# Attention with routing: VectorE's routing work in pieces between its other work, row scales on GpSimd

## The chip, the cores and the metric

The kernel runs on one core of a Trainium2 chip. The metric is device time in microseconds, of which three runs were made. A profiled execution gives the trace. Below, TensorE (PE) multiplies matrices, VectorE (DVE) and ScalarE (ACT) work element by element, GpSimd (POOL) does so too and issues the indirect transfers, and SyncE (SP) issues most other transfers.

## The reference

An input of 64 channels by 128 by 128 positions goes through a layer of attention and then a mixture of experts with two of eight experts for each token.

```python
x = x + conv(ln_c(x))              # attention, then projection
t = to_tokens(x)                   # 8192 tokens of 128 numbers
t = t + ffn(ln_t(t))               # mixture of experts

def conv(pair_rep):                # C_Z=64, H=W=128, 4 heads of 32
    x = (pair_rep - mu) * rsqrt(var + EPS) * ln_w + ln_b     # over all elements
    scores = einsum('bhcij,bhcik->bhijk', q, k) * scale + bias
    a = softmax(scores)
    o = g * einsum('bhijk,bhcik->bhcij', a, v)               # g = sigmoid(...)
    return einsum('oc,bcij->boij', wrep_w, o) + wrep_b

def ffn(x):                        # D=128, H=512, E=8
    top_w, top_i = top_k(x @ Wg + bg, 2)
    w_dense = sum(one_hot(top_i) * softmax(top_w))
    for e in range(E):
        out = out + w_dense[:, e] * (gelu(x @ W1[e] + b1[e]) @ W2[e] + b2[e])
```

The operation ln_c normalises each row of 128 positions over its last axis, and ln_t does the same with each token; a token here is a row of 128 numbers after the first residual.

## The kernel before

**Start.** The input xt lies as 128 partitions by 64 rows of 128. It is loaded in four chunks of 16 rows, half by SP and half by ScalarE's queue (load_half, line 519), and behind it ln_w in four chunks and then ln_b in four chunks. VectorE takes row statistics of two chunks, computes their row scales (row_scales, line 498: a chain of 18 linked instructions with a reciprocal root) and goes on to the other two. ScalarE normalises the rows with them. VectorE then copies and splits the projection weights (lines 923 to 937), computes the scale over all elements, and per chunk multiplies by ln_w (line 945) and adds ln_b in two halves (line 951). TensorE waits for those halves and computes the attention bias with two small matmuls for each of the 64 rows (line 1283).

**Attention.** Each of 32 units covers four rows of the attention. The work is pipelined over steps s = 0 to 34; in step s every engine runs its own list (the functions called step), which handles unit s, s-1, s-2 and s-3 at once. VectorE's step begins at line 1015: logits (line 991), low parts of the probabilities (978) and of v (972), the residual of unit s-3 (1013), normalisation of unit s-2 (1003, 1004). GpSimd gates (684), takes low parts of x (672) and issues scatters (700). Each engine's list is a queue in order: whoever waits holds all behind.

**Routing inside attention.** Once rows of x are finished, tokens are prepared for the experts while attention goes on. The 64 token groups of 128 come in batches of 16, 12, 12 and 24; the first three are handled within the steps. A plan (line 441) says in which step what happens for a batch: statistics per group of four (VectorE), row scales of the batch (VectorE, end of step 11, 17 and 23), normalisation of a group (GpSimd, the steps after), transposes and gate logits (TensorE), the pick of two experts (VectorE, four pieces, two at the end of each of two steps), ranks (TensorE), positions (VectorE, end of the step of the ranks: 19, 24 and 30). The token rows are then scattered to memory by GpSimd, one indirect transfer for 128 rows: the first choices, and after second_choice (line 1139, VectorE, which waits until all first choices of the batch have landed) the second ones. The plan of scatters (line 462) gives up to 5 a step, 8 from step 32 on. Second choices are set up at the end of steps 25, 32 and 34.

**After attention** VectorE works through a long linked chain (from line 1181): scales of the expert weights, the fourth batch, and its tables. Then 78 tiles of 256 rows go through the experts.

Of the kernel before, what the change touches and what calls it, by code (L numbers as in the profile page):

```python
# [25 lines left out]
P = 128  # L26
# [42 lines left out]
def build(nc, x, ln_w, ln_b, wq, wk, wv, wb, wg_w, wg_b, wrep_w, wrep_b, Wg, bg, W1, b1, W2, b2, out):  # L69
# [3 lines left out]
    D = HC // NH  # L73
# [25 lines left out]
    with ExitStack() as ctx:  # L99
# [26 lines left out]
        rstd2 = sb("rstd2", [P, HALF])  # L126
        gtmp = sb("gtmp", [P, 8])
# [95 lines left out]
        turned = sba("turned", [P, 1])  # L223
# [60 lines left out]
        wrep_reordered = sem("wrep_reordered")  # L284
        weights_ready = sem("weights_ready")
# [31 lines left out]
        rows_scaled = sem("rows_scaled")  # L317
        xn_ready = sem("xn_ready")
# [122 lines left out]
        def plan():  # L441

            stats, scale, rows_at, turns, gates, picks, ranks, second = ({} for _ in range(8))
# [13 lines left out]
            return stats, scale, rows_at, turns, gates, picks, ranks  # L457

        stats_at, scale_at, rows_at, turns_at, gates_at, picks_at, ranks_at = plan()
        rank_step = {b: s for s, b in ranks_at.items()}  # L460

        def scatter_plan():
# [20 lines left out]
        def meta_count(b, k):  # L483

            order = sorted([(rank_step[c], 0, c) for c in range(3)] + [(s, 1, c) for s in second_at for c in second_at[s]])
            return order.index(next(o for o in order if o[1] == k and o[2] == b)) + 1
# [31 lines left out]

        def load_half(engine, f):
# [14 lines left out]
            for c in range(CH):  # L534
                engine.dma_start(lnb_at[c][k], lbv[f, :, chunk(c), :]).then_inc(lnb_in[c], 16)
# [96 lines left out]
        def _(pool):  # L632
# [29 lines left out]
            chain.link(nc.gpsimd.memset(blank[:], 0.0))  # L662
            last = nc.gpsimd.iota(pad_place[:], [[TILE, 2 * PADS], [P, 2]], base=2 * TOKENS, channel_multiplier=1)
            last.then_inc(const_ready, 1)

# [22 lines left out]
            def normal_rows(g):  # L688

                pool.wait_ge(rows_scaled, sum(1 for c in scale_at if c < {g_: t for t, g_ in rows_at.items()}[g]))  # L690
# [3 lines left out]
                last.then_inc(xn_ready, 1)  # L694

# [7 lines left out]
            def step(s, p):  # L703
# [7 lines left out]
                if s in rows_at:  # L711
# [31 lines left out]
        def _(act):  # L743
# [5 lines left out]
            chain.link(nc.scalar.activation(square_junk[:, 0:C], wraw[:, 2, 0, :], ACT.Square, accum_out=sums[:, 0:1]))  # L749
            for c in range(CH):  # L750
                act.wait_ge(rows_ready, c // 2 + 1)
# [155 lines left out]
        def _(dve):  # L907
            chain = Chain(dve, dve_step)

            for b in range(2):  # L910
                for c in (2 * b, 2 * b + 1):
# [3 lines left out]
                k = slice(2 * b * CR, 2 * (b + 1) * CR)  # L915
# [7 lines left out]
            dve.wait_ge(const_ready, 1)  # L923
            dve.wait_ge(w_in, 13 * 16)
            lo = slice(B2_ROWS - 1, B2_ROWS)
            for row in (slice(0, 1), lo):
                chain.link(nc.vector.tensor_copy(bg_f[row], bgrow[row]))
            chain.link(nc.vector.tensor_copy(bg_parts[:], bg_f))
            chain.link(nc.vector.tensor_tensor(bg_parts[lo], bg_f[lo], bg_parts[lo], ALU.subtract))
            chain.link(nc.vector.tensor_copy(ones_r[:], ones[:]))  # L930
            dve.wait_ge(w_transposed, 1)
            chain.link(nc.vector.tensor_copy(w4[:], PT[0][:].rearrange("p (n c) -> p n c", n=4)))
# [598 lines left out]
```

## Time and profile before

| | us |
|---|---|
| median of three runs (lowest to highest) | 892.4 (892.28 to 893.3) |
| the profiled execution | 893.86 |
| its span, from the first to the last instruction | 892.1 |
| TensorE busy | 678.9 |
| VectorE busy | 650.2 |
| ScalarE busy | 615.4 |
| GpSimd busy | 403.7 |
[...]

Busy time is an engine's own; a share is a mean over stages with different limits. A row of the timeline gives the start from the beginning of the span, the time taken, the engine, the line, the operation with what it writes and reads, how many were merged, and in brackets the idle time before it and what ended it. DVE in such a row stands for VectorE, and so on.

### The profile page before, as it was taken

What the parts mean: (1) busy time and instruction counts of PE and PEld (TensorE: products, weight loads), DVE (VectorE), ACT (ScalarE), POOL (GpSimd) and SP (SyncE); (2) the same over time, 40 slices, a digit from 0 to 9 for tenths busy, and PEclk for the clock granted to TensorE, in tenths of its full rate; (3) what the DMA queues carried; (4) which work ended last, traced back from release to release, by engine and by line L of the source; (5) the groups of instructions that cost most, each with busy time, mean ns of one, the idle gap of its engine ahead of it and who ended that gap; (6) DMA issues with size and microseconds to landing.
All of it is one profiled execution on the core that took longest, in us unless ns stands there. A gap on an engine that the chain in (4) does not pass through costs nothing.

```text
span 892.1 us, 23091 instructions
## 1 busy us (share of the span) xinstructions
PE 678.9 (76%) x7161; PEld 552.3 (62%) x7162; DVE 650.2 (73%) x2360; ACT 615.4 (69%) x1548; POOL 403.7 (45%) x469
## 2 busy tenths in 40 slices
PE   0079888887996879578977636299888888999980
PEld 0078777775775667457755425278766766888870
DVE  2983688887778777776677584778676766899974
ACT  0862999996996769568876652078766776888870
POOL 4000122223433256346553760047777777566661
PEclk9999999998998889779988755599999999999995
DMA  9959500000000000000000132113323323435457
GB/s 204 252 122 209 65 3 2 3 1 2 2 2 2 1 16 32 4 13 23 29 25 17 45 90 55 44 48 83 89 80 84 88 81 95 147 87 155 151 159 257
DMA packets 65926, 63.98 MB, mean 72 GB/s; under 512 B 21159, under 2 KB 57065, under 8 KB 64299
## 3 DMA queue, kind: packets, MB, share of 16 engines
q1 hardware_dynamic: 54170, 34.90, 16.7%
q0 software_dynamic: 9152, 18.76, 6.3%
q10 hardware_dynamic: 2512, 9.18, 3.9%
q8 instruction: 48, 0.79, 0.4%
q14 instruction: 44, 0.35, 0.1%
HBM read 35.88 MB, written 26.93 MB: 70 GB/s over the span
## 4 chain that ended last, share of the span: by engine, by line
PE 48%; DVE 19%; POOL 9%; issue 8%; ACT 8%; DMA 6%; SPq 1%; ACTq 0%; POOLq 0%; DVEq 0%
PE PT L1500 8%; POOL expert_out L728 5%; PE PT L1338 5%; DMA shared<-in_L_conv_ln_b 4%; PE B L1368 4%; ACT L L801 4%; PE S L1326 4%; POOL routed L700 4%; PE B L1283 3%; PE S L1483 3%; DVE pl L978 3%; PE S L1485 3%; PE S L1484 3%; PE A L1295 2%; DVE xt L1013 2%
## 5 line engine op out<-in xcount | busy, mean ns | idle before, releaser
L728 POOL DMA_INDIRECT expert_out<-yo,rows_all x156 | 156.2, 1001 | 88.4 <-ACT yo L895 52.2
L887 ACT ACTIVATE hf<-S,b_sb,inv_hscale 128x256 f32<-128x256 f32 x312 | 150.8, 563 | 47.2 <-PE S L1485 46.4
L801 ACT ACTIVATE L<-L,lmin 128x128 f32<-128x128 f32 x512 | 159.3, 392 | 0.4
L700 POOL DMA_INDIRECT routed<-pay,pos x128 | 124.4, 972 | 70.7 <-issue 34.4
L991 DVE CUSTOM_DVE_ANT_0 L<-S,biasN 128x128 f32<-128x128 f32 x512 | 117.2, 284 | 15.4 <-issue 13.7
L684 POOL TENSOR_TENSOR og<-on,rden 128x256 f32<-128x256 f32 x64 | 39.2, 615 | 191.2 <-DVE on L1004 129.9
L1236 DVE SCALAR_TENSOR_TENSOR hl<-hf,hscale,hh 128x512 f16<-128x512 f32 x156 | 117.7, 755 | 5.5
L1234 DVE TENSOR_SCALAR hh<-hf,hscale 128x512 f16<-128x512 f32 x156 | 77.4, 496 | 54.9 <-ACT hf L887 54.9
L1483 PE MATMUL S<-fx_h,w_h 128*128 128x256 f16 x312 | 86.2, 276 | 12.5 <-issue 11.5
L796 ACT ACTIVATE ph<-PT 128x512 f16<-128x512 f32 x128 | 75.9, 595 | 25.4 <-PE B L1355 17.0
L1338 PE MATMUL PT<-identity,L 128*128 128x128 f32 x512 | 81.9, 297 | 12.4 <-ACT L L801 12.4
L672 POOL TENSOR_TENSOR xs<-x,xs 64x512 fp32r<-64x512 f32 x32 | 41.3, 1290 | 105.7 <-ACT xs L777 68.6
L978 DVE TENSOR_TENSOR pl<-PT,ph 128x512 f16<-128x512 f32 x128 | 84.1, 683 | 6.3 <-ACT ph L796 6.0
L1500 PE MATMUL PT<-w_h,hh 128*128 x624 | 86.5, 220 | 2.1 <-DVE hl L1236 2.1
L1484 PE MATMUL S<-fx_l,w_h 128*128 128x256 f16 x312 | 85.9, 275 | 0.0
L1485 PE MATMUL S<-fx_h,w_l 128*128 128x256 f16 x312 | 85.9, 275 | 0.0
L1500 PE MATMUL PT<-w_l,hh 128*128 x624 | 85.8, 219 | 0.0
L1500 PE MATMUL PT<-w_h,hl 128*128 x624 | 85.7, 219 | 0.0
L1326 PE MATMUL S<-qk_all 32*128 32x128 f32 x1024 | 78.8, 295 | 0.7 <-ACT qk_all L783 0.7
L1295 PE MATMUL A<-xs,w4h 128*128 128x512 f32 x64 | 46.8, 732 | 40.4 <-DVE vl L972 39.3
L1338 PEld LDWEIGHTS PT<-identity,L 128*128 128x128 f32 x512 | 62.8, 152 | 20.3 <-ACT L L801 14.4
L1326 PEld LDWEIGHTS S<-qk_all 32*128 32x128 f32 x1024 | 66.1, 197 | 8.3 <-issue 5.9
(236 smaller groups left out, 1705.0 us busy)
## 6 DMA issues: line engine op xcount, KB each, us to landing
rows_all<-routed SPq DMA_DIRECT2D x78, 130.0 KB
shared<-expert_out SPq DMA_DIRECT2D x6, 768.0 KB, 5.5
shared<-in_L_ffn_W SPq DMA_DIRECT2D x8, 512.0 KB, 7.3
routed<-blank SPq DMA_DIRECT2D x30, 129.0 KB, 2.8
expert_out<-yo,rows_all POOLq DMA_INDIRECT x156
out<-xt SPq DMA_DIRECT2D x6, 384.0 KB, 5.1
xt<-in_x ACTq DMA_DIRECT2D x4, 512.0 KB, 10.2
xt<-in_x SPq DMA_DIRECT2D x4, 512.0 KB, 14.6
```

The lines of the kernel that those rows point to most:

```text
L700: pool.indirect_dma_start(routed[TABLE_OF[b]], bass.IndirectOffsetOnAxis(ap=pos[k][:, row:row + 1], axis=0), source[:, part_row(b, i), :], ...
L728: pool.indirect_dma_start(expert_out, bass.IndirectOffsetOnAxis(ap=row_place[t % IN_BUFS][:, k, W + 1:W + 2], axis=0), yo[t % YO_BUFS][:, ...
L801: last = nc.scalar.activation(L[p][:, h, i, :], L[p][:, h, i, :], ACT.Exp, scale=-1.0, bias=lmin[p][:, h * R + i:h * R + i + 1])
L887: last = nc.scalar.activation(hf[p][:, b, :], S[2 * p + pair][:, k * TILE:(k + 1) * TILE], ACT.Gelu, scale=inv_hscale[:, 0:1], bias=b1_fla ...
L991: last = nc.vector.tensor_tensor_reduce(out=L[p][:, h, i, :], in0=S[h][:, i * P:(i + 1) * P], in1=biasN[:, h, :], scale=-float(D) ** -0.5, ...
L1236: nc.vector.scalar_tensor_tensor(hl[p][:, b, :], hf[p][:, b, :], hscale[:, 2:3], hh[p][:, b, :], ALU.mult, ALU.subtract).then_inc(hl_ready, 1)
L1326: last = nc.tensor.matmul(S[h][:, c], q[d, c], k[d, c], start=True, stop=True)
L1338: last = nc.tensor.transpose(PT[i % 2][:, h * P:(h + 1) * P], L[p][:, h, i, :], identity[:])
L1483: nc.tensor.matmul(dst, w1_h[:, block_at], fx_h[p][:], start=True, stop=False)
L1484: nc.tensor.matmul(dst, w1_h[:, block_at], fx_l[p][:], start=False, stop=False)
L1485: last = nc.tensor.matmul(dst, w1_l[:, block_at], fx_h[p][:], start=False, stop=True)
L1500: last = nc.tensor.matmul(PT[p][:, k * P:(k + 1) * P], h_part[p][:, b, k * P:(k + 1) * P], w_part[:, block_at], start=False, stop=b == HB ...
```

## The change

Scales of rows in batches 0 to 2 go from VectorE to GpSimd, as 17 linked instructions with a power instead of the reciprocal root by iteration, in the same steps 11, 17 and 23. GpSimd waits for the statistics, and a new count tells when they are done. GpSimd normalises the groups of the first two batches as before; VectorE normalises those of the third, in steps 24 to 26.

On VectorE three places stand within a step: A behind the third logits and ahead of the residual, B behind the fourth logits and ahead of normalisation, D behind the second normalisation. The four pieces of a pick go to D, A, B and D of two steps (17 and 18, 22 and 23, 28 and 29). Positions are cut in three: D in the step of ranks, then A (weights and the row's address, which lets scatters go) and B in the next step. The second choice moves from the end of a step to behind place A, and to steps 26, 33 and 34.

The plan of scatters gives 2 in a step with row scales, 3 in one with rows to normalise, else 5, and 8 from step 32 on. In order of batch and choice (b, k), the scatters of the last steps were 31: 5 x (2,0); 32: 7 x (2,0); 33: 8 x (1,1); 34: 4 x (1,1); behind them 12 x (2,1). They become 31: 2 x (1,0) and 3 x (2,0); 32: 8 x (2,0); 33: 8 x (1,1); 34: 4 x (1,1), 1 x (2,0), 3 x (2,1); behind them 9 x (2,1).

At the start ln_w and ln_b are loaded in turn, chunk by chunk; row scales come in three chains, of chunk 0, of chunk 1 and of chunks 2 and 3; the copies of the weights go to ScalarE and their low parts, with the gate's bias, to GpSimd; and VectorE multiplies chunk 0 by ln_w ahead of the scale over all elements.

```diff
@@ plan()
-                pieces = ((0, 1), (2, 3))
-                for q, piece in enumerate(pieces):
-                    picks[c + m + 2 + q] = (b, piece)
-                ranks[c + m + 2 + len(pieces)] = b
+                for piece, at in enumerate(((2, "D"), (3, "A"), (3, "B"), (3, "D"))):
+                    picks[c + m + at[0], at[1]] = (b, piece)
+                ranks[c + m + 4] = b
+                for piece, at in enumerate(((4, "D"), (5, "A"), (5, "B"))):
+                    places[c + m + at[0], at[1]] = (b, piece)
@@ scatter_plan()
-                quota = 5 if s < UNITS else 8
+                quota = 2 if s in scale_at else 3 if s in rows_at else 5 if s < UNITS else 8
...
-                        second_at.setdefault(min(s + 2, LAST - 1), []).append(b)
-                        waiting[2 * b + 1][3] = min(s + 2, LAST - 1) + 1
+                        waiting[2 * b + 1][3] = min(s + 2, LAST - 1)
+                        second_at.setdefault(waiting[2 * b + 1][3], []).append(b)
@@ start
+        ROW_CHAINS = ((0, 1), (1, 2), (2, 4))
...
                 engine.dma_start(lnw_at[c][k], lwv[f, :, chunk(c), :]).then_inc(lnw_in[c], 16)
-            for c in range(CH):
                 engine.dma_start(lnb_at[c][k], lbv[f, :, chunk(c), :]).then_inc(lnb_in[c], 16)
@@ gpsimd, start
+            pool.wait_ge(w_in, 13 * 16)
...
+            chain.link(nc.gpsimd.tensor_copy(bg_parts[:], bg_f))
+            chain.link(nc.gpsimd.tensor_tensor(bg_parts[lo], bg_f[lo], bg_parts[lo], ALU.subtract))
+            chain.link(nc.gpsimd.tensor_copy(ones_r[:], ones[:]))
+            pool.wait_ge(w4_copied, 2)
+            for f in range(2):
+                k = slice(f * C, (f + 1) * C)
+                last = nc.gpsimd.tensor_tensor(w4l[k, f], w4[k], w4h[k], ALU.subtract)
...
@@ gpsimd, steps
+            def scale_rows(b):
...
+                pool.wait_ge(stats_done, (first + n) // R)
+                chain.link(nc.gpsimd.tensor_tensor(a, me, mo, ALU.subtract))
...
+                chain.link(nc.gpsimd.tensor_tensor(y, v, minus_half[:].broadcast_to([P, n]), ALU.pow))
+                for _ in range(2):
+                    chain.link(nc.gpsimd.tensor_tensor(a, y, y, ALU.mult))
+                    chain.link(nc.gpsimd.tensor_tensor(a, a, v, ALU.mult))
+                    chain.link(nc.gpsimd.tensor_scalar(a, a, -0.5, 1.5, ALU.mult, ALU.add))
+                    chain.link(nc.gpsimd.tensor_tensor(y, y, a, ALU.mult))
...
                 unit(s, p, 0, low_x)
-                if s in rows_at:
+                if s in scale_at:
+                    pool.wait_ge(xs_ready, min(s + 1, UNITS))
+                    scale_rows(scale_at[s])
+                if s in rows_at and rows_at[s] not in VECTOR_ROWS:
                     pool.wait_ge(xs_ready, min(s + 1, UNITS))
                     normal_rows(rows_at[s])
@@ scalar, start
+            act.wait_ge(w_transposed, 1)
+            for part in (w4, w4h):
+                nc.scalar.activation(part[:], PT[0][:].rearrange("p (n c) -> p n c", n=4), ACT.Copy).then_inc(w4_copied, 1)
@@ vector, start
-            for b in range(2):
-                for c in (2 * b, 2 * b + 1):
+            for first, stop in ROW_CHAINS:
+                for c in range(first, stop):
...
-            chain.link(nc.vector.tensor_copy(w4[:], PT[0][:].rearrange("p (n c) -> p n c", n=4)))
-            chain.link(nc.vector.tensor_copy(w4h[:], w4[:]))
...
+            multiply_weights(0)
             dve.wait_ge(rowvar_summed, 1)
@@ vector, step
                 unit(s, p, 1, logits, 2)
+                route(s, "A")
+                for b in second_at.get(s, ()):
+                    second_choice(b)
+                if s in rows_at and rows_at[s] in VECTOR_ROWS:
+                    dve.wait_ge(rows_scaled, 3)
+                    normal_rows(rows_at[s], pay[0])
                 unit(s, p, 3, residual)
                 unit(s, p, 1, logits, 3)
+                route(s, "B")
                 unit(s, p, 2, normalise, 0)
...
                 unit(s, p, 2, normalise, 1)
+                route(s, "D")
                 unit(s, p, 0, low_v, 0)
-                if s in ranks_at:
-                    positions(ranks_at[s])
-                for b in second_at.get(s, ()):
-                    second_choice(b)
-                if s in scale_at:
-                    scale_rows(scale_at[s])
-                if s in picks_at:
-                    pick(*picks_at[s])
```

## Rows read from the trace of the kernel before

**Rows 1.** Table of stretches, attention from step 11 on; busy time (instructions), clock, DMA.

```profile
core 0: us, PE busy (x) PEld busy (x) DVE busy (x) ACT busy (x) POOL busy (x), PEclk, DMA share, GB/s
186.29:520.78 334.49, 263.47 (x2845) 207.24 (x2843) 249.26 (x1236) 248.00 (x650) 153.72 (x177) 0.88 0.05 16
```

**Rows 2.** The same table, cut at residuals: steps 10 to 12, 18, 27, 32.

```profile
175.64:186.29 10.65, 9.63 (x117) 7.75 (x116) 8.37 (x45) 10.12 (x30) 2.49 (x3) 1.00 0.01 2
186.29:197.25 10.96, 9.66 (x117) 7.68 (x116) 9.32 (x49) 10.18 (x29) 2.50 (x3) 1.00 0.01 2
197.25:214.51 17.26, 11.40 (x117) 8.79 (x116) 12.52 (x64) 10.89 (x31) 5.62 (x7) 0.86 0.01 1
...
272.40:291.95 19.55, 11.82 (x125) 9.56 (x124) 14.80 (x72) 10.98 (x31) 5.77 (x7) 0.83 0.01 2
...
411.41:427.73 16.32, 13.99 (x129) 11.04 (x128) 9.45 (x51) 11.63 (x31) 11.93 (x13) 0.80 0.12 38
...
485.15:495.22 10.07, 9.43 (x114) 7.10 (x113) 8.35 (x45) 8.71 (x25) 4.78 (x7) 0.96 0.08 25
```

**Rows 3.** Timeline of VectorE, end of step 17 to the residual of step 18.

```profile
278.67 0.55 DVE L502 TENSOR_TENSOR mean<-rowstat 128x12 f32<-128x12 f32 x1
...
279.67 1.23 DVE L505 SCALAR_TENSOR_TENSOR tmp_a<-tmp_a 128x12 f32<-128x12 f32 x1
...
283.82 0.28 DVE L1086 TENSOR_REDUCE top<-lg 128x16 f32<-128x128 f32 x1
...
285.16 0.42 DVE L1091 TENSOR_TENSOR oh<-r_b,key 128x128 f32<-128x128 f32 x1
...
291.95 0.76 DVE L1013 SCALAR_TENSOR_TENSOR xt<-B,brep,xt 64x512 f32<-64x512 f32 x1 [2.69 <-PE B L1368]
```

**Rows 4.** Timeline of VectorE, the residual of step 11.

```profile
197.25 0.74 DVE L1013 SCALAR_TENSOR_TENSOR xt<-B,brep,xt 64x512 f32<-64x512 f32 x1 [0.37 <-PE B L1368]
```

**Rows 5.** Timeline of VectorE, 23 rows of the fourth batch normalised after attention.

```profile
530.98 6.14 DVE L1063 TENSOR_SCALAR pay<-xt,mean,rstd 128x128 f32<-128x128 f32 x23
```

**Rows 6.** Timeline of GpSimd: linked casts at the start; attention.

```profile
9.81 0.29 POOL L656 CAST before_h<-gt 128x128 f16<-128x128 f32 x1
10.17 0.29 POOL L657 CAST ones_h<-ones 128x128 f16<-128x128 f32 x1
...
202.69 0.62 POOL L684 TENSOR_TENSOR og<-on,rden 128x256 f32<-128x256 f32 x1 [2.04 <-DVE on L1004]
...
223.44 3.12 POOL L692 TENSOR_SCALAR pay<-xt,mean,rstd 128x128 f32<-128x128 f32 x4
...
279.60 1.27 POOL L672 TENSOR_TENSOR xs<-x,xs 64x512 fp32r<-64x512 f32 x1 [0.42 <-ACT xs L777]
```

**Rows 7.** Start: chain of waits (first row; start, us), timeline of VectorE, of TensorE.

```profile
10.32 37.39 DMA shared<-in_L_conv_ln_b
...
18.78 3.19 DVE L495 BATCH_NORM_STATS2 rowstat<-xt 128x6 f32<-128x128 f32 x16 [6.88 <-DMA xt<-in_x]
...
43.61 2.29 DVE L945 TENSOR_TENSOR x<-x,shared 128x2048 f32<-128x2048 f32 x1
47.82 2.48 DVE L951 SCALAR_TENSOR_TENSOR x<-x,grstd,shared 128x1024 f32<-128x1024 f32 x2 [1.92 <-DMA shared<-in_L_conv_ln_b]
...
49.25 20.62 PE L1283 MATMUL B<-wb_sb,x 128*128 128x8 f32 x96 [11.16 <-DVE x L951]
```

**Rows 8.** End of attention: timelines of GpSimd, VectorE; transfers (last: landing time).

```profile
501.70 1.01 POOL L700 DMA_INDIRECT routed<-pay,pos  x1 [0.54 <-DVE pay L1145]
...
510.59 0.96 POOL L700 DMA_INDIRECT routed<-pay,pos  x1 [0.30 <-issue]
...
514.99 0.61 POOL L684 TENSOR_TENSOR og<-on,rden 128x256 f32<-128x256 f32 x1 [1.71 <-DVE on L1004]
...
507.42 0.86 DVE L495 BATCH_NORM_STATS2 rowstat<-xt 128x6 f32<-128x128 f32 x4
...
520.78 0.76 DVE L1013 SCALAR_TENSOR_TENSOR xt<-B,brep,xt 64x512 f32<-64x512 f32 x1
...
routed<-pay,pos POOLq DMA_INDIRECT x128, 2.3
```

More of the change, by code:

```diff
@@ L317, in build @@
         rows_scaled = sem("rows_scaled")
+        stats_done = sem("stats_done")
         xn_ready = sem("xn_ready")
@@ L441, in plan @@
         def plan():
-            stats, scale, rows_at, turns, gates, picks, ranks, second = ({} for _ in range(8))
+            stats, scale, rows_at, turns, gates, picks, ranks, places = ({} for _ in range(8))
             for g in range(GROUPS - 1):
@@ L662, in _ @@
             chain.link(nc.gpsimd.memset(blank[:], 0.0))
+            chain.link(nc.gpsimd.memset(minus_half[:], -0.5))
             last = nc.gpsimd.iota(pad_place[:], [[TILE, 2 * PADS], [P, 2]], base=2 * TOKENS, channel_multiplier=1)
             last.then_inc(const_ready, 1)
+            pool.wait_ge(w_in, 13 * 16)
+            lo = slice(B2_ROWS - 1, B2_ROWS)
+            for row in (slice(0, 1), lo):
+                chain.link(nc.gpsimd.tensor_copy(bg_f[row], bgrow[row]))
+            chain.link(nc.gpsimd.tensor_copy(bg_parts[:], bg_f))
[5 more added lines that the diff above has]
+                last = nc.gpsimd.tensor_tensor(w4l[k, f], w4[k], w4h[k], ALU.subtract)
+                if f:
+                    last.then_inc(weights_ready, 1)
+                else:
+                    chain.link(last)
             def low_x(u, p):
@@ L914, in _ @@
                 chain.link(last)
-                k = slice(2 * b * CR, 2 * (b + 1) * CR)
+                k = slice(first * CR, stop * CR)
                 row_scales(chain, k, 1e-6)
@@ L921, in _ @@
             nc.vector.tensor_reduce(gstat[:, 0:1], tmp_b[:], AX_X, ALU.add).then_inc(rowvar_ready, 1)
[L923 to L931, printed above, removed]
-            chain.link(nc.vector.tensor_copy(w4[:], PT[0][:].rearrange("p (n c) -> p n c", n=4)))
-            chain.link(nc.vector.tensor_copy(w4h[:], w4[:]))
-            for f in range(2):
-                k = slice(f * C, (f + 1) * C)
-                last = nc.vector.tensor_tensor(w4l[k, f], w4[k], w4h[k], ALU.subtract)
-            last.then_inc(weights_ready, 1)
+            multiply_weights(0)
             dve.wait_ge(rowvar_summed, 1)
@@ L1051, in statistics @@
                 dve.wait_ge(res_done, 2 * g + 2)
-                chain.link(row_statistics(g * R, (g + 1) * R))
+                row_statistics(g * R, (g + 1) * R).then_inc(stats_done, 1)
             def scale_rows(b):
                 first, n = BATCHES[b]
+                dve.wait_ge(stats_done, (first + n) // R)
                 row_scales(chain, slice(first, first + n), 1e-5)
-                nc.vector.memset(turned[:], 0.0).then_inc(rows_scaled, 1)
             def normal_rows(g, to):
@@ L1115, in positions @@
                 a, c, f = r_a[:, 0:n, :], r_b[:, 0:n, :], posf[:, 0:n]
-                for j in range(2):
-                    chain.link(nc.vector.tensor_tensor(c, a, oh[j][:, 0:n, :], ALU.mult))
-                    chain.link(nc.vector.tensor_reduce(f, c, AX_X, ALU.add))
-                    chain.link(nc.vector.tensor_copy(pos[j][:, rows], f))
+                for piece in (0, 2):
+                    if piece in pieces:
+                        j = piece // 2
+                        chain.link(nc.vector.tensor_tensor(c, a, oh[j][:, 0:n, :], ALU.mult))
+                        chain.link(nc.vector.tensor_reduce(f, c, AX_X, ALU.add))
+                        chain.link(nc.vector.tensor_copy(pos[j][:, rows], f))
+                if 1 not in pieces:
+                    return
                 dve.wait_ge(gate_exp, b + 1)
```

44 lines of the change are left out of this document (33 added, 11 removed).

## Prediction

> **What bounds the kernel now.** I read the table of stretches first, then the lists of instructions by engine, then the chain of work that ended last. One stretch holds the question: from 186.29 to 520.78 us, where steps 11 to 34 of attention run, TensorE's granted clock is 0.88 on average and TensorE, the busiest engine, works for 79% of it [rows 1]. I cut that stretch at each residual instruction of VectorE (line 1013), which comes once a step; "the interval of step s" is the time from the residual of step s-1 to that of step s. Two quiet intervals take 10.65 and 10.96 us, with ScalarE busy for 10.1 to 10.2 of that and a clock of 1.00 [rows 2]. The long ones, but for one, follow bursts of VectorE. The interval of step 12 takes 17.26 us at a clock of 0.86, that of step 18 19.55 us at 0.83 [rows 2]. Ahead of step 18's residual VectorE spends 278.67 to 285.9 us on row scales (line 502 and on) and half of a pick (line 1086 and on), then idles 2.69 us on TensorE [rows 3]. So a burst is paid twice: in its own length, and in matmuls that then run at half clock. The intervals from 197.25 to 495.22 us are 21, steps 12 to 32, together 298.0 us (the third and the last row of [rows 2] begin and end them). The exception is step 27, 16.32 us with GpSimd busy for 11.93 [rows 2]; there GpSimd normalises a group and issues five scatters.
>
> **What the change does to the steps.** The sum goes by VectorE's busy time per interval. A quiet interval holds 9.32 us of it with statistics, 8.37 without, which is a share of 0.85 and 0.79 [rows 2].
>
> Prices: four wide routing instructions go from 283.82 to 285.16, 0.335 us each with their link [rows 3]. The 18 row-scale instructions take 278.67 to 283.82, 5.15 us; two are stretched (0.55 and 1.23 us, where the unstretched ones take some 0.2), and without that excess a narrow one comes to 0.2 us with its link [rows 3]. So pick pieces 0 to 2 (three wide each) cost 1.0 us, piece 3 (three wide, a narrow one, a memset) 1.2; position pieces 0 and 2 (two wide, a narrow one) 0.87 each; piece 1, five narrow ones with strided writes, between 1.0 and 1.4, taken as 1.2; reading ranks (one wide, one narrow) 0.5. Four rows normalised by VectorE cost 4 x 6.14/23 = 1.07, with the wait 1.1 [rows 5]. Setting up the second choice costs 0.4.
>
> Busy time per interval after the change. Step 18: 8.4 + 1.0 + 1.0 = 10.4. Step 19: 9.3 + 1.0 + 1.2 = 11.5. Step 20: 8.4 + 0.5 + 0.87 + 1.2 = 11.0. Step 21: 9.3 + 0.87 = 10.2. Steps 23 to 26: 11.3, 11.7, 13.0 and 10.8 (the rows of the third batch are in the last three). Steps 29 to 32: 11.3, 10.6, 11.9 and 9.2. These twelve sum to 132.9. At the quiet share of 0.85 they take 156.4 us. The other nine: step 12 falls to the quiet 10.7; steps 13 to 17, from 214.51 to 272.40, stay at 57.9 [rows 2]; 22, 27 and 28 take the mean of these, 11.6 each; 103.4 together. In all 259.8 against 298.0: **38.2 us gained**. Bounds: the share was reached where VectorE wasn't the limit, so it may go higher; at 0.90 the gain is 46.9. At 0.80, near the quiet interval without statistics, it is 28.5. I take 0.85 because pieces of about 1 us are close to the gaps that are there anyway: 0.37 us before the residual of 197.25, for one [rows 4]; none is long enough to hold TensorE back as a burst of 4 to 7 us does.
>
> **Row scales on GpSimd.** 17 linked instructions on tiles of 12 or 16 columns, three times. Statistics end some 1.2 us ahead of the residual, near 196.0 in step 11 [rows 4]; the second gating instruction, for which the transposes of og wait, starts at 202.69, and the first needs 0.61 before it [rows 6]. That leaves 6.1 us free. No row shows such a chain, or a power, on GpSimd. Nearest are two linked casts of 128 columns, 9.81 to 10.17, 0.36 us a link, which makes 17 x 0.36 = 6.1; narrower tiles should take less [rows 6]. From above: a row normalised by GpSimd takes 0.78, so 17 take 13.3, 7.2 late, three times 21.6 us [rows 6]. I take the cast and price it at nothing; what hides it is GpSimd's idle time before the second gating. GpSimd starts this chain a step ahead of VectorE's use, so VectorE's new wait for the third scales, with the residual and all of its step queued behind it, should find them done. Step 27 loses its 12 us of GpSimd work by the smaller quota and VectorE's rows; that is in the 11.6 above.
>
> When VectorE and GpSimd meet, VectorE waits: line 505 took 1.23 us at 279.67, while GpSimd's 1.27 us subtraction of 279.60 ran [rows 3, 6]. [...]
>
> **Start.** The first ln_b chunk lands at 10.32 + 37.39 = 47.7 us [rows 7]; VectorE's multiplication of chunk 0 (2.29 us) and its two additions (2.48) surround that wait, and TensorE begins its 128 small matmuls at 49.25, 96 of them in 20.62 us, 0.215 each [rows 7]. With ln_w and ln_b in turn the first ln_b is 6th of 12 chunks, not 9th. Second and ninth land at 18.78 and 47.7, so 4.13 a chunk and 35.3 for the sixth. Now VectorE decides: its second statistics wait for that second chunk [rows 7], so the last scales end near 37.4 as before. The copies and splits of weights go to ScalarE, which stands ahead of its rows until the first scales come, and to GpSimd, with nothing else queued; their price is nothing as long as they end before TensorE's first projection, some 20 us later, and beyond that it is the excess. Multiplication (to 39.7), the reciprocal root of 12 narrow instructions (to 42.0), first half of the addition: 43.3, against 49.1. Later chunks are ready at 4.6 to 6 us apart, less than 32 matmuls' 6.9, so TensorE stays fed and ends **5.9 us** earlier. Bounds 4 to 6.5.
>
> **End of attention: a new wait.** The quota changes which scatters are late. Before, all twelve first-choice scatters of the third batch are out by step 32; now the twelfth stands in step 34, behind four second-choice ones of the second batch. VectorE's second choice of the third batch waits for its landing, and stands ahead of the last residual. Also, the second choice of the second batch moves from the end of step 32 (GpSimd's first of eight scatters at 501.70) to step 33 behind statistics that end near 508.3 [rows 8]. Then eight scatters go from 509.0 at 1.27 each (the first and the eighth stand at 501.70 and 510.59, [rows 8]) to 519.1. The last gatings follow, to 520.3 instead of 515.6; five scatters to 526.7; landing 2.3 later [rows 8], 529.0. Second choice and residual then end at 530.2, where now they end at 522.0 (residual at 520.78). The preparation of the second stage hangs on that chain link by link: **8.2 us lost**. Bounds 4 (landing and part of the scatters are overtaken) and 10.
>
> **The sum.** 38.2 + 5.9 - 8.2 = 35.9 us. The profiled execution took 893.86 us (span 892.1), 1.5 over the median of 892.4. 893.86 - 35.9 = 858.0; against the median 856.5. I say **857**.
>
> **Rivals.** (a) Pieces cost what bursts cost: VectorE's share in the burst intervals is 14.80/19.55 = 0.76 and 12.52/17.26 = 0.73 [rows 2]. At 0.75 the twelve intervals take 177.2, the gain is 17.4, the time 878. For it: each piece stands ahead of work that others wait for. Against it: the share there is low because of half clock behind one long hold. (b) GpSimd's chain costs 0.78 a link: 21.6 late, 879. (c) No wait at the end, since scatters get ahead: 849. (d) Slower: GpSimd's chain, through the power above all, holds the second gating, so og, its transposes and the residual. It passes 35.9 us in three chains when each is 12 us late, that is from 18 us on, or 12 us for the power alone; at 20 us a chain the time is 857 + 3 x 13.9 = 899. Only the absence of a power in the trace speaks for it.
>
> **How the numbers follow.** Forecast 0.64, (a) 0.12, (b) 0.08, (c) 0.12, (d) 0.04. Range: share 0.90 with the small loss at the end gives 845, (c) a little less with it; (a) and (b) give 878 and 879. I take 843 to 879. What a measurement can tell here is about 0.2%, 1.8 us. Of (a) and (b) 0.02 fall within it; of (d) 0.01: faster 0.94, same 0.03, slower 0.03.
>
> **What would show it.** Intervals of 12 to 14 us in steps 18 to 20, 23 to 26 and 29 to 31, at a clock near 1.00; step 12 at 10.7, step 27 at 11.6. GpSimd's chain under 6 us and gating 1 right behind its input. TensorE's first small matmul near 43.3. VectorE idle on scattered rows ahead of the last residual, and some 8 us more from step 32's residual to the last one's end. The forecast is wrong if half clock persists in the routing steps or if gating comes late after row scales.

## The result and the profile after

| | before | after |
|---|---|---|
| median, runs side by side (lowest to highest), us | 892.34 (888.46 to 893.3) | 859.11 (855.5 to 861.2) |
| ratio (95% interval) | | 0.9638 (0.9602 to 0.9673) |
| span of the profiled execution, us | 892.1 | 859.0 |
| VectorE / GpSimd busy, us | 650.2 / 403.7 | 632.3 / 418.4 |
| mean granted TensorE clock (1.00 is full speed) | 0.908 | 0.917 |

The change is faster by 33.2 us. 857 was forecast, the range was 843 to 879. The interval of the ratio is some 3 us to either side, more than the 1.8 us that the forecast counted on. By stretch, from the residual instructions of VectorE (line 1052 now), in us:

| stretch | before | after | difference | forecast |
|---|---|---|---|---|
| start, to the first residual | 110.76 | 105.45 | -5.3 | -5.9 |
| steps 12 to 32 | 297.97 | 261.51 | -36.5 | -38.2 |
| steps 33 and 34 | 25.56 | 33.72 | +8.2 | +8.2 |
| sum | | | -33.6 | -35.9 |

What lies between (steps 4 to 11) and behind (from the last residual to the end) adds 0.5.

The table of stretches of the kernel after, in us from the span's start; busy time (instructions) of each engine, then TensorE's granted clock, DMA share and rate. First attention from step 11 on, then the intervals of steps 12, 18, 19, 20, 24 and 25:

```profile
core 0: us, PE busy (x) PEld busy (x) DVE busy (x) ACT busy (x) POOL busy (x), PEclk, DMA share, GB/s
181.00:487.19 306.19, 253.37 (x2845) 205.61 (x2843) 231.84 (x1193) 246.97 (x650) 162.52 (x216) 0.90 0.07 20
...
191.97:208.11 16.14, 12.87 (x117) 10.22 (x116) 8.44 (x46) 11.12 (x31) 11.23 (x20) 0.79 0.01 2
267.11:279.44 12.33, 10.78 (x126) 8.89 (x126) 10.55 (x53) 10.85 (x33) 9.96 (x20) 1.00 0.01 2
279.44:291.46 12.02, 9.65 (x117) 7.77 (x116) 11.15 (x57) 10.60 (x30) 6.11 (x8) 1.00 0.01 2
291.46:303.73 12.27, 10.92 (x139) 8.80 (x137) 10.31 (x56) 10.96 (x30) 5.63 (x7) 1.00 0.01 1
340.92:358.53 17.61, 12.64 (x117) 10.25 (x116) 10.96 (x57) 10.90 (x31) 10.04 (x18) 0.81 0.04 13
358.53:371.24 12.71, 10.49 (x131) 8.15 (x129) 11.95 (x63) 11.01 (x29) 2.65 (x4) 1.00 0.01 3
```

Two things are to be seen beside [rows 1, 2]. The routing steps 18 to 20 and 25, which took 14.24 to 19.55 us before, now take 12.0 to 12.7 at full clock, and VectorE works for 11.15 of 12.02 and 11.95 of 12.71 us. Steps 12 and 24 are the exceptions: 16.1 and 17.6 us at a clock of 0.79 and 0.81, although VectorE does little in step 12 (8.44 us).

What holds step 12 is GpSimd's chain of row scales. Its timeline in the kernel after:

```profile
190.76 0.24 POOL L723 TENSOR_TENSOR tmp_a<-rowstat 128x16 f32<-128x16 f32 x1 [1.25 <-DVE rowstat L499]
...
192.62 2.94 POOL L729 TENSOR_TENSOR rstd<-rstd,minus_half 128x16 f32<-128x16 f32 x1
...
198.34 0.26 POOL L736 TENSOR_SCALAR mean<-mean 128x16 f32<-128x16 f32 x1
198.68 1.19 POOL L705 TENSOR_TENSOR og<-on,rden 128x256 f32<-128x256 f32 x2
```

Ordinary links take 0.20 to 0.26 us and start 0.30 apart, but the power takes 2.94. The chain lasts from 190.76 to 198.60, 7.84 us, and both gating instructions wait behind it. Who waits for gating, on the timelines of ScalarE, VectorE and TensorE:

```profile
199.39 0.38 ACT L838 ACTIVATE gt<-A 128x256 f32<-128x256 f32 x1 [2.27 <-POOL og L705]
...
200.08 0.43 DVE L1011 TENSOR_TENSOR vl<-A,vh 128x256 f16<-128x256 f32 x1 [2.80 <-ACT vh L839]
...
200.56 0.46 PE L1364 MATMUL A<-w4h,xs 128*128 128x256 f32 x1 [2.30 <-DVE vl L1011]
...
202.67 2.08 PE L1378 MATMUL S<-qk_all 32*128 32x128 f32 x16
```

ScalarE's tanh of a new unit overwrites the buffer gt, and the kernel lets it start only when the first gating of the unit two before is done (line 836). The copy vh stands behind it, VectorE's low part of v waits for that, and TensorE for the low part. The gating itself does not read gt: its row has on and rden, and VectorE had made on out of gt (line 1043) by 194.62. So this wait is stricter than the data need; by these rows a wait for line 1043 would have let ScalarE go on at 197.12, when it fell idle. No run tried it. The table of stretches shows the cost on either side of the end of VectorE's wait:

```profile
196.91:200.08 3.17, 1.09 (x8) 0.86 (x8) 0.37 (x2) 0.90 (x4) 2.46 (x8) 1.00 0.00 0
200.08:208.11 8.03, 7.55 (x34) 5.93 (x35) 3.82 (x22) 5.61 (x15) 4.42 (x5) 0.57 0.00 0
```

TensorE does 1.09 us of work in 3.17, then runs at 0.57 for 8 us. For most of that the granted clock reads 0.50 (from 201.50 to 207.00), what the forecast calls half clock; in the kernel before it reads the same from 210.25 to 214.51, behind the burst ahead of step 12's residual. Sixteen score matmuls (line 1378) of the interval take 2.08 us behind the wait and 1.16 at 194.02, ahead of it.

The end of attention, on GpSimd and VectorE:

```profile
467.10 1.00 POOL L743 DMA_INDIRECT routed<-pay,pos  x1 [6.29 <-DVE pay L1197]
...
477.28 1.20 POOL L705 TENSOR_TENSOR og<-on,rden 128x256 f32<-128x256 f32 x2
...
486.77 0.18 DVE L1196 COPY pay<-weight 128x12 f32<-128x12 f32 x1 [7.83 <-DMA routed<-pay,pos]
...
487.19 0.76 DVE L1052 SCALAR_TENSOR_TENSOR xt<-B,brep,xt 64x512 f32<-64x512 f32 x1
```

This is the wait that was forecast [rows 8]: GpSimd idles for 6.29 us until the second choice of the second batch is set up, the last gating stands behind eight scatters, and VectorE waits 7.83 us for rows to land, with the last residual behind.

The start, on VectorE and TensorE:

```profile
38.02 2.28 DVE L963 TENSOR_TENSOR x<-x,shared 128x2048 f32<-128x2048 f32 x1
...
42.52 2.48 DVE L990 SCALAR_TENSOR_TENSOR x<-x,grstd,shared 128x1024 f32<-128x1024 f32 x2
...
43.96 20.62 PE L1335 MATMUL B<-wb_sb,x 128*128 128x8 f32 x96 [5.21 <-DVE x L990]
```

No wait for ln_b is left in front of the addition; TensorE starts at 43.96 instead of 49.25 [rows 7].

### The profile page after: what moved, and what is told of

Read it like the earlier page. It is cut to its first block, busy times and chain, and to the rows that moved or that the text cites. A ratio compares the mean times of both kernels' runs of the same rounds, so it can differ in the third digit from the quotient of the medians.

```text
span 859.0 us, 23093 instructions
## 1 busy us (share of the span) xinstructions
PE 670.5 (78%) x7161; PEld 551.0 (64%) x7162; DVE 632.3 (74%) x2324; ACT 614.8 (72%) x1550; POOL 418.4 (49%) x516
## 4 chain that ended last, share of the span: by engine, by line
PE 49%; DVE 19%; issue 8%; POOL 8%; ACT 7%; DMA 6%; SPq 1%; ACTq 0%; POOLq 0%; DVEq 0%
PE PT L1552 9%; PE PT L1390 5%; PE S L1378 4%; PE S L1535 3%; POOL expert_out L774 3%; POOL routed L743 3%; PE B L1335 3%; ACT L L850 3%; PE S L1537 3%; PE S L1536 3%; DVE xt L1052 2%; PE B L1420 2%; DVE pl L1017 2%; DMA expert_out<-yo,rows_all 2%; DVE L L1030 2%
## 5 line engine op out<-in xcount | busy, mean ns | idle before, releaser
L1535 PE MATMUL S<-fx_h,w_h 128*128 128x256 f16 x312 | 86.5, 277 | 12.7 <-issue 11.5
L1390 PEld LDWEIGHTS PT<-identity,L 128*128 128x128 f32 x512 | 62.3, 151 | 17.5 <-ACT L L850 12.7
L1405 PE MATMUL B<-vh,ph 128*128 128x33 f16 x512 | 53.5, 181 | 22.7 <-DVE xt L1052 17.3
## 6 DMA issues: line engine op xcount, KB each, us to landing
xt<-in_x ACTq DMA_DIRECT2D x4, 512.0 KB, 10.1
```

Source lines behind the costliest of these rows:

```text
L1390: last = nc.tensor.transpose(PT[i % 2][:, h * P:(h + 1) * P], L[p][:, h, i, :], identity[:])
L1535: nc.tensor.matmul(dst, w1_h[:, block_at], fx_h[p][:], start=True, stop=False)
```

## Experiments

The theory after the result: the pieces bring what they were to bring; the chain on GpSimd, with the power, takes part of it back in steps 12 and 24; the plan of scatters takes 8 us back at the end. Each run had the kernel before beside it; ratios are to that. Edits are against the kernel after. Intervals come from one execution each, and some move without an edit that touches them: over the kernels with pieces, step 15 took 12.0 to 14.4 us and step 26 11.7 to 13.5 with its rows on VectorE; with ln_w and ln_b in turn the first residual came between 104.0 and 105.9.

**burst** puts the pieces together again, one burst at the end of a step as in the kernel before, and leaves all else. It tells the forecast from rival (a), by which pieces cost what bursts cost.

```diff
                 unit(s, p, 1, logits, 2)
-                route(s, "A")
...
                 unit(s, p, 1, logits, 3)
-                route(s, "B")
...
                 unit(s, p, 2, normalise, 1)
-                route(s, "D")
                 unit(s, p, 0, low_v, 0)
+                if (s, "B") in picks_at:
+                    route(s, "B")
+                route(s, "D")
+                route(s + 1, "A")
+                if (s + 1, "B") in places_at:
+                    route(s + 1, "B")
```

> All of the change stays, but VectorE's pick and position pieces stand together at the end of a step again, as before the change. Theory (the place of a piece decides, since a hold of 3 us or more is paid again in half clock): the twelve intervals of steps 18 to 21, 23 to 26 and 29 to 32, 150.6 us in the changed kernel, come back to about 177 (19: 14, 20: 19, 25: 16, 29: 14.6, 30: 15.2, 31: 16), so some 25 us more, 884. Rival (VectorE's total work decides, wherever it stands): the intervals grow by less than 8 us, 859 to 867.

Measured: 885.46 us, ratio 0.9952 (0.9923 to 0.9982). Steps 12 to 32 take 286.97 us instead of 261.51. The table of stretches for steps 12 to 32, first in the kernel after, then in burst, and for burst's steps 18 and 20; then a piece of burst on VectorE and GpSimd:

```profile
191.97:453.48 261.51, 230.61 (x2599) 188.41 (x2597) 207.20 (x1092) 221.91 (x601) 139.09 (x187) 0.93 0.05 14
...
191.28:478.25 286.97, 239.02 (x2599) 190.95 (x2597) 215.37 (x1091) 222.77 (x601) 139.18 (x187) 0.90 0.04 13
...
264.46:280.37 15.91, 11.97 (x125) 9.58 (x124) 10.85 (x53) 10.91 (x31) 10.27 (x19) 0.89 0.01 2
...
294.14:313.11 18.97, 13.90 (x138) 10.95 (x137) 12.80 (x59) 11.24 (x31) 8.70 (x10) 0.76 0.04 11
```

```profile
287.73 1.30 DVE L1142 TENSOR_TENSOR oh<-r_b,key 128x128 f32<-128x128 f32 x1
...
287.61 1.27 POOL L693 TENSOR_TENSOR xs<-x,xs 64x512 fp32r<-64x512 f32 x1 [1.16 <-ACT xs L826]
```

The place of the pieces is worth 25.5 us in the attention steps. The twelve routing intervals sum to 176.7 us here and 150.6 in the kernel after. Rival (a) had priced them at 177.2: VectorE works for 0.77 of them in burst, near the 0.75 of (a), and for 0.85 in the kernel after. Two things tell the kernels apart. TensorE's clock is 0.90 in burst and 0.93 in the kernel after. And the same instructions of VectorE take 8.2 us more in burst (215.37 against 207.20): at the end of a step nine of the routing instructions run beside GpSimd's low part of x (line 693) and take 0.9 to 1.3 us each, as the one above does (0.40 and 0.68 in the kernel after). What each of the two is worth alone, no run shows. The holds of 3 us or more in the expectation are not where the loss begins: in the kernel after, a wait of TensorE of 2.30 us (to 200.56) was followed by 7.6 us at a mean clock of 0.55, and in burst one of 3.11 us (to 292.08) was followed by 1.00 to the end of its interval. Against 297.97 before, the other 11.0 us come from the rest of the change: 6.7 in the twelve, 1.9 in step 12, 2.4 in step 27.

**nopow** and **split** ask what in GpSimd's chain costs steps 12 and 24. nopow leaves the power out (a constant 0.6 stands in its place, so that scales of rows are only near their values). split computes the same as the kernel after, but cuts the chain behind the power: the rest comes one step later, behind low_x, and gating stands between.

```diff
@@ nopow
-                chain.link(nc.gpsimd.tensor_tensor(y, v, minus_half[:].broadcast_to([P, n]), ALU.pow))
+                chain.link(nc.gpsimd.tensor_scalar(y, v, 0.0, 0.6, ALU.mult, ALU.add))
@@ split: all behind the power now in scale_rows_end(b); in step(s, p)
                 unit(s, p, 0, low_x)
+                if s - 1 in scale_at:
+                    pool.wait_ge(xs_ready, min(s + 1, UNITS))
+                    scale_rows_end(scale_at[s - 1])
```

> The power on GpSimd is left out: a constant 0.6 is written in its place by an ordinary instruction, so the row scales are only near their values, and routing may differ a little. Theory (the chain of row scales holds the first gating, and ScalarE's tanh with it): the chain falls from 7.8 to 5.2 us in step 11, gating starts at about 196.1 instead of 198.7, the interval of step 12 falls from 16.1 to 11, that of step 24 from 17.6 to 15, 7 to 8 us less in all, 851 to 852. Rival (GpSimd's many small instructions take VectorE's way to memory, or the clock falls for another reason): step 12 stays above 14 us and the time within 2 us of 859.

> GpSimd's chain of row scales is cut behind the power; the second part stands in the next step, behind the low part of x. Same arithmetic. Theory (what counts is when the first gating starts): it starts near 195.7 in step 11 and the interval of step 12 falls from 16.1 to 11; that of step 24 falls from 17.6 to about 15, since two scatters still stand ahead of its gating; 7 to 8 us less, 852. Rival (the sum of GpSimd's work in two steps decides): step 13 takes back what step 12 gives, the time stays within 2 us of 859.

Measured: nopow 850.18 us, ratio 0.9553 (0.9503 to 0.9602); split 850.86, ratio 0.9542 (0.9484 to 0.9601). Step 12 takes 10.66 us in both, step 24 15.16 and 13.11 (about 15 was expected in both). Timelines of GpSimd and the interval of step 12, nopow first, then split:

```profile
191.41 0.20 POOL L729 TENSOR_SCALAR rstd<-rstd 128x16 f32<-128x16 f32 x1
...
194.72 0.62 POOL L705 TENSOR_TENSOR og<-on,rden 128x256 f32<-128x256 f32 x1
...
190.74:201.40 10.66, 9.67 (x117) 7.75 (x117) 8.37 (x45) 10.14 (x30) 7.59 (x19) 1.00 0.01 2
```

```profile
191.22 2.94 POOL L729 TENSOR_TENSOR rstd<-rstd,minus_half 128x16 f32<-128x16 f32 x1
194.24 0.62 POOL L705 TENSOR_TENSOR og<-on,rden 128x256 f32<-128x256 f32 x1
...
190.55:201.21 10.66, 9.68 (x117) 7.77 (x116) 8.38 (x45) 10.13 (x30) 7.58 (x14) 1.00 0.01 2
...
223.56:237.90 14.34, 13.87 (x131) 12.14 (x130) 9.76 (x51) 11.08 (x30) 5.85 (x8) 0.76 0.01 1
```

In both, the first gating begins 3.7 to 4.0 us after the residual at which the interval begins, and the interval is the quiet 10.66 us at full clock. In the kernel after it begins 6.7 us after it (191.97 to 198.68), and the interval is 16.14. So a late first gating is the cause, whatever work stands ahead of it, and 2.7 to 3.0 us of lateness cost 5.5. The price does not grow evenly: in step 24 gating began 5.2 us (split) and 5.6 us (quota0, below) behind the residual at a clock of 1.00, and 6.3 us behind it (nopow) at 0.81. Taken out as a plain instruction, the power's slot costs 0.20, so its price is 2.7 us. In split the last row shows that a gain is not kept whole: step 15, which has no routing piece, takes 14.34 us at 0.76 (12.74 after, 14.30 in nopow, 12.03 in burst). In split the clock reads 0.50 there from 228.0 to 232.0; why it falls in some kernels wasn't found out.

**quota0** leaves the two scatters out of the steps with a chain (they come later): in the kernel after, two of step 23 stand between the chain and the first gating of step 24.

```diff
-                quota = 2 if s in scale_at else 3 if s in rows_at else 5 if s < UNITS else 8
+                quota = 0 if s in scale_at else 3 if s in rows_at else 5 if s < UNITS else 8
```

> No scatters in steps with row scales, so two scatters move from step 23 to step 24. Theory (they hold the first gating of step 24 by 2.8 us): its interval falls from 17.6 to about 15, the time by 2.5 us. Rival (the chain alone sets that interval, VectorE's rows of the third batch behind it): no difference in step 24.

Measured: 851.58 us, ratio 0.955 (0.9491 to 0.9609). Step 24 takes 11.92 us instead of 17.62; step 12 stays at 16.13, as it has no scatters. The end of the chain on GpSimd, first in the kernel after, then in quota0, with the latter's step 24:

```profile
346.09 0.25 POOL L736 TENSOR_SCALAR mean<-mean 128x12 f32<-128x12 f32 x1
346.83 1.09 POOL L743 DMA_INDIRECT routed<-pay,pos  x1 [0.49 <-POOL mean L736]
...
349.21 1.19 POOL L705 TENSOR_TENSOR og<-on,rden 128x256 f32<-128x256 f32 x2
```

```profile
345.06 0.25 POOL L736 TENSOR_SCALAR mean<-mean 128x12 f32<-128x12 f32 x1
345.39 1.21 POOL L705 TENSOR_TENSOR og<-on,rden 128x256 f32<-128x256 f32 x2
...
339.81:351.73 11.92, 9.69 (x117) 7.76 (x116) 11.41 (x58) 10.14 (x30) 9.13 (x17) 1.00 0.02 8
```

More came than expected: gating begins 5.6 us after the interval's start instead of 8.3 (340.92 to 349.21), 2.7 earlier, and the interval loses 5.7, because TensorE's clock also stays at 1.00 (0.81 after). So in step 24 the chain of 7.05 us alone is hidden. The profiled execution is 8.5 us shorter than that of the kernel after; 3.0 of that lie ahead of the first residual and behind the last one, outside the steps that the edit is about.

**firsts**, **order_only** and **tail** test the wait at the end. firsts sends all first choices ahead of second ones, order_only does so from step 32 on alone, tail in addition sets up the second choice of the second batch in step 32 instead of 33.

```diff
@@ firsts
-                for item in waiting:
+                for item in sorted(waiting, key=lambda w: w[1]):
@@ order_only, tail
-                for item in waiting:
+                for item in sorted(waiting, key=lambda w: w[1] if s >= UNITS else 0):
@@ tail
-                        waiting[2 * b + 1][3] = min(s + 2, LAST - 1)
+                        waiting[2 * b + 1][3] = min(s + (1 if b == 1 else 2), LAST - 1)
```

> The plan of scatters hands out first choices ahead of second ones; nothing else differs. The third batch's first choices are then all out in step 32 and the second batch's second choice is set up in step 30. Theory (VectorE's wait for a late scatter, and the last gatings behind eight scatters that start late, cost 8.2 us): the two intervals of steps 33 and 34, 33.7 us together in the changed kernel, come back to 25.6, the time to 851. Rival (the end is long because of half clock and ScalarE's squares of weights, whatever GpSimd does): they stay above 31 us.

> From step 32 on the plan hands out first choices ahead of second ones, so the last first choice of the third batch is the first scatter of step 33; all else as in the changed kernel. Theory: VectorE's wait of 7.8 us in step 34 goes, but seven scatters of step 33 still start only behind the second choice in step 33 and hold the last gatings, so steps 33 and 34 take 28 to 30 us together (33.7 in the changed kernel, 25.6 before), step 32 stays at 10.1. Rival (the wait is the whole loss): 25.6.

> As order_only, and the second choice of the second batch is set up in step 32 instead of 33, so that step 33's scatters can start at once. Theory: steps 33 and 34 come back to 25.6 us together with step 32 still at 10.1 (giving first choices precedence from step 20 on made step 32 4.6 us longer, since five scatters that waited for positions stood ahead of its gating); 851. Rival (the eight scatters of a step hold the gating in any case): 29 or more for the two steps.

| | median, us | ratio (95% interval) | step 32, us | steps 33 and 34, us |
|---|---|---|---|---|
| after | 859.11 | 0.9638 (0.9602 to 0.9673) | 10.07 | 33.72 |
| firsts | 855.99 | 0.9612 (0.9566 to 0.9658) | 14.71 | 25.33 |
| order_only | 852.89 | 0.9568 (0.9526 to 0.961) | 10.08 | 27.71 |
| tail | 849.89 | 0.9531 (0.9488 to 0.9574) | 10.10 | 24.80 |

The plan of scatters makes the 8.2 us. The order from step 32 on brings 6.0 of them: 27.71 us are left, 28 to 30 were expected. The rest is the set-up of the second batch's second choice, which comes earlier in firsts and tail: 25.33 and 24.80 us, where the kernel before took 25.56. But firsts pays in step 32. GpSimd in firsts, then its step 32, then GpSimd in the kernel after:

```profile
444.83 1.01 POOL L743 DMA_INDIRECT routed<-pay,pos  x1 [3.87 <-DVE pay L1180]
...
450.96 1.18 POOL L705 TENSOR_TENSOR og<-on,rden 128x256 f32<-128x256 f32 x2
...
443.95:458.66 14.71, 11.96 (x113) 9.33 (x112) 8.94 (x50) 9.30 (x27) 10.87 (x12) 0.74 0.14 43
```

```profile
440.69 1.01 POOL L743 DMA_INDIRECT routed<-pay,pos  x1 [0.28 <-POOL xs L693]
...
447.32 0.61 POOL L705 TENSOR_TENSOR og<-on,rden 128x256 f32<-128x256 f32 x1
```

In firsts all five scatters of step 31 need positions that VectorE has just set (line 1180); GpSimd waits 3.87 us for them, and gating behind them comes at 450.96, 7.0 us after the residual that begins the interval (443.95; in the kernel after 3.9, 443.40 to 447.32). Two scatters of an older batch filled that wait in the kernel after. order_only keeps them, and its gap is in step 33, on GpSimd:

```profile
465.28 0.95 POOL L743 DMA_INDIRECT routed<-pay,pos  x1 [5.14 <-DVE pay L1197]
```

The second choice of the second batch is still set up in step 33. Moved to step 32, in tail, that wait is gone and steps 33 and 34 are at 24.80. The time of firsts can't be told apart from that of the kernel after; that of tail can.

**oldln** loads ln_w in four chunks and then ln_b, as before.

```diff
                 engine.dma_start(lnw_at[c][k], lwv[f, :, chunk(c), :]).then_inc(lnw_in[c], 16)
+            for c in range(CH):
                 engine.dma_start(lnb_at[c][k], lbv[f, :, chunk(c), :]).then_inc(lnb_in[c], 16)
```

> Only the order of the loads at the start is undone: four chunks of ln_w and then four of ln_b. Theory (the place of the first ln_b in the queue is what brings the start forward): the first small matmul goes back to 49 us, the first residual from 105.45 to 110.8, the time up by 5.3 to 864. Rival (VectorE's shorter list at the start is what counts): the first residual moves by less than 1.5 us.

Measured: 864.19 us, ratio 0.9687 (0.9632 to 0.9742). VectorE and TensorE at the start of oldln, with TensorE's fourth group of score matmuls, then that group in the kernel after:

```profile
47.06 2.48 DVE L991 SCALAR_TENSOR_TENSOR x<-x,grstd,shared 128x1024 f32<-128x1024 f32 x2 [4.82 <-DMA shared<-in_L_conv_ln_b]
...
48.49 20.62 PE L1336 MATMUL B<-wb_sb,x 128*128 128x8 f32 x96 [10.00 <-DVE x L991]
...
96.97 2.08 PE L1379 MATMUL S<-qk_all 32*128 32x128 f32 x16
```

```profile
92.05 1.16 PE L1378 MATMUL S<-qk_all 32*128 32x128 f32 x16
```

The wait for ln_b is back, and TensorE starts 4.5 us later than with chunks in turn: nearly the whole gain at the start is the order of loads. The first residual is 6.6 us later (112.00 against 105.45). The other 2 us come behind the start: the fourth group of score matmuls still takes 2.08 us in oldln and 1.16 in the kernel after, so TensorE ran slowly for longer, though the granted clock reads 1.00 in both stretches. Why was not found out.

**poolrows** lets GpSimd normalise the third batch too.

```diff
-        VECTOR_ROWS = range(BATCHES[2][0] // R, (BATCHES[2][0] + BATCHES[2][1]) // R)
+        VECTOR_ROWS = ()
```

> GpSimd normalises the rows of the third batch, too; the quota of scatters stays small in these steps. Theory (GpSimd has room in these steps with three scatters, VectorE little): steps 25 and 26 get up to 1 us shorter each, and the time is within 2 us of 859. Rival (GpSimd becomes late as in step 27 before the change): the intervals of steps 25 to 27 grow by 4 us or more together.

Measured: 856.39 us, ratio 0.9605 (0.9547 to 0.9663), not to be told apart from the kernel after. The rows' step 25 in poolrows (that of the kernel after stands above):

```profile
358.32:370.28 11.96, 10.49 (x131) 8.17 (x129) 11.20 (x59) 10.64 (x29) 5.64 (x7) 1.00 0.01 2
```

On VectorE the rows make step 25 some 0.75 us longer. Step 26 shows no such difference: 11.59 us in poolrows, and with the rows on VectorE 12.17 in the kernel after but 11.71 in oldln. No gain of this part of the change is shown here.

**combo** takes split, firsts and quota0 together.

> The split chain, no scatters in steps with row scales, and first choices ahead of second ones, together. If the three causes are separate, the gains add: step 12 at 11, step 24 at 13, steps 33 and 34 at 25.6 together, 840 to 843. If the chain's price and the scatters' are one and the same, 846 to 849.

Measured: 848.02 us, ratio 0.9494 (0.9429 to 0.956): the 846 to 849 of gains that do not add. Step 24 takes 13.20 us, no less than with split alone (13.11): the gains of split and quota0 do not add. Step 32 takes 14.98, as firsts costs it.

**split_tail** takes split and tail; **split_tail_q** adds the quota of 0.

> The tail's plan and the chain of row scales cut in two, together. The causes lie in different steps, so the gains should add: 8 us from steps 33 and 34, 7 to 8 from steps 12 to 24: 842 to 844. If they don't: 847 or more.

> As split_tail, with no scatters in steps with row scales. With the chain cut, the first gating of step 24 waits for two scatters at most until 0.5 us after its input: expected within 2 us of split_tail. If scatters in that step still cost what they cost without the cut (7 us): 836.

Measured: split_tail 843.35 us, ratio 0.947 (0.9427 to 0.9512); split_tail_q 843.01, ratio 0.9453 (0.9419 to 0.9486). Both came as expected. Against the kernel after, split_tail takes 250.61 us instead of 261.51 in steps 12 to 32 and 24.79 instead of 33.72 in 33 and 34. These beat both kernels, by about 16 us against the kernel after and 48 against the one before. Attention from step 11 on in split_tail, by the table of stretches:

```profile
181.08:467.44 286.36, 245.44 (x2845) 198.92 (x2843) 231.74 (x1193) 246.62 (x650) 161.78 (x216) 0.95 0.06 18
```

VectorE's, ScalarE's and GpSimd's work is that of the kernel after to within 0.8 us each; 19.8 us of span and a clock of 0.95 instead of 0.90 are the difference.

## Why the prediction was right, and where it was off

**The sign, the size and the two side terms held.** The start brought 5.3 us of 5.9. The last scales ended at 37.45 as forecast (37.4), but three instructions of 0.22 us for the sum over all elements stand between them and the multiplication (38.02); the sum had left them out, and TensorE started at 43.96 instead of 43.3. (With the same start it began between 42.2 and 44.0 in the other runs, so that half a microsecond is within what moves by itself.) The end cost 8.2 us, as worked out link by link. The last gating began 10.2 us after the first of the eight scatters (467.10 to 477.28; forecast 10.1), and the fifth of the scatters behind it, which ended at 484.70, had landed 2.1 us later (forecast 2.3).

**VectorE's work and share were mis-sized, to the good.** Twelve routing intervals were to take 156.4 us and took 150.6, with 17.62 for step 24, where GpSimd was late. The other eleven took 133.0 against 142.6. More than half of these 9.6 us is the work: VectorE works for 116.5 us there, where the prices had given 121.2, which is 5.5 us at the share of 0.85. The rest is the share, 0.88; 0.93 and 0.94 were reached in steps 19, 25 and 31. Over all twelve the share is 0.85 as forecast, but only because step 24 has 0.62. The quiet steps had only shown a share that VectorE needed, not one that it could reach; the text said so and kept 0.90 as a bound. Steps 13 to 17, 22, 27 and 28 took 2.1 more than forecast, with a mean clock of 0.86 to 0.87 in steps 15, 17 and 28.

**The term that failed was GpSimd's chain, priced at nothing.** "6.1 us free", and "I take the cast and price it at nothing". The link was no dearer than the cast, 0.30 us where 0.36 had been its bound. Two things were wrong. The power, for which there was no row, costs 2.94 us for 16 columns and 2.31 for 12, so that the chains take 7.84 and 7.05 us. And the free time was counted to the second gating, which the transposes wait for, while ScalarE waits for the first one, before it overwrites gt (line 836). By the forecast's own count a chain of 7.84 us would have been 1.7 late. Step 12 took 16.14 instead of 10.7, 5.4 us more, as low clock (0.79) came on top. In step 17 the same chain with 12 columns (265.81 to 272.88) left ScalarE waiting for 1.41 us only, the clock stayed at 1.00, and step 18 took 12.33 us (12.29 without the power). In step 24 chain and scatters together made gating late: the two scatters behind the chain are an item of the plan for which the sum had no term, and without them (quota0) or with the chain cut (split) the step took 11.92 or 13.11 us.

So steps 12 to 32 came out only 1.7 us off by luck, with errors against each other: 5.4 lost in step 12, 3.8 in step 24 (17.6 against 13.8) and 2.1 in the quiet steps, 9.6 won in the eleven routing steps.

**The rivals.** (a) was decided by burst: its 177.2 us are near what bursts take (176.7). (b) would have needed 0.78 us a link; it is 0.30. (c) is not what happened: VectorE waited 7.83 us. (d) is the right mechanism at a small price: the power does hold gating, and makes a chain 2.1 to 2.7 us longer, not 12. VectorE's wait for the third scales was forecast free and is: its rows in steps 24 to 26 (line 1111, 0.34 us each) stand without a wait in front.

**Pieces that met GpSimd** cost little: from step 18 to step 32 four routing instructions took 0.68 us, each beside a gating of 0.61 or 0.62. One of them on VectorE and GpSimd in the kernel after:

```profile
334.29 0.68 DVE L1135 TENSOR_TENSOR r_a<-lg,top 128x96 f32<-128x96 f32 x1
335.00 0.26 DVE L1136 TENSOR_TENSOR r_b<-r_a,order 128x96 f32<-128x96 f32 x1
...
334.24 0.62 POOL L705 TENSOR_TENSOR og<-on,rden 128x256 f32<-128x256 f32 x1 [3.55 <-DVE on L1043]
```

The instruction that met gating took 0.68 us, the like one behind it 0.26, and the same line without a meeting (342.69) 0.26 too. So this meeting in step 23 cost 0.42 us. The forecast's "When VectorE and GpSimd meet, VectorE waits" is too wide: in the kernel before, a routing instruction of VectorE (line 1087, 284.14) took 0.29 us beside the 3.26 us in which GpSimd normalised a group (line 692, 284.08). Step 23 took 13.98 us at a clock of 0.76 (forecast 13.3); the meeting is not what made it long, for nopow has it too (0.67 us) and takes 12.48 at 1.00.

## What to carry to other kernels

Work in pieces of about 1 us between other work cost this kernel's attention steps 25 us less than the same work in one burst. TensorE's clock was then higher (0.93 against 0.90 over steps 12 to 32), and the nine routing instructions that took 0.9 to 1.3 us beside GpSimd's low part of x in the burst did not meet it in pieces; the shares of the two were not measured apart. When a chain moves to an idle engine, look at every wait for what stands behind it in that engine's queue, those that guard a buffer against overwriting too (and whether they ask for more than the data need), and price an operation that no row shows by a run of its own. When quotas or pieces shift a queue of transfers, follow the order to its last item: here 8 us were lost by first choices that fell behind second ones and by a second choice that was set up a step later.

## What the runs showed of the hardware

A power on GpSimd took 2.94 us on 128x16 and 2.31 on 128x12, 0.63 more for four more columns, while a multiplication or addition on such tiles took 0.20 to 0.26 and started 0.30 after the one before. A wait of 2.30 us of TensorE in the kernel after (to 200.56) was followed by 7.6 us at a mean clock of 0.55; one of 1.39 us in step 18 (to 274.92) by 1.00. In the kernel before, eleven waits of 1.71 to 7.26 us in steps 12 to 31 were each followed by 0.50 to 0.75 over the next 6 us; in burst one of 3.11 us was followed by 1.00. So the cost of a hold was mostly more than its length, but its length alone did not tell it: 5.5 and 5.7 us for gating that was 2.7 to 3.0 us late (steps 12 and 24).
